# Gathered attention: paired scores in row halves, values stationary in column halves, transposes and value products later

**Profiler page.** The page is one execution under the profiler, slowest core; times in us unless marked ns, Lnnn a source line. Parts: engine busy times, 40 slices in busy tenths (PEclk is TensorE's granted clock), DMA queues, the critical chain, the costliest instruction groups (busy, mean ns, idle before and its releaser), DMA issues. The chain is left out here.

```text
span 4950.7 us, 77232 instructions
## 1 busy us (share of the span) xinstructions
PE 4320.9 (87%) x27192; PEld 2662.4 (54%) x27192; DVE 3104.4 (63%) x6178; ACT 2535.9 (51%) x5404; POOL 1281.8 (26%) x1361
## 2 busy tenths in 40 slices
PE   3799999999999999999999999999998308999998
PEld 1355555555555555555555555555555207888887
DVE  3666666666666666666666666666663365666666
ACT  0455555555555555555555555555555413444443
POOL 1122222222222222222222222222221103444343
PEclk8899999999999999999999999999999759999998
DMA  3222211222111221122211222211200001222121
GB/s 108 74 69 72 65 61 61 65 67 68 62 61 61 66 70 61 61 71 72 65 61 61 64 69 66 64 61 61 63 23 18 6 21 60 75 75 75 61 75 60
DMA packets 192660, 307.37 MB, mean 62 GB/s; under 512 B 40416, under 2 KB 80288, under 8 KB 192288
## 3 DMA queue, kind: packets, MB, share of 16 engines
q1 hardware_dynamic: 192288, 302.48, 19.4%
HBM read 182.52 MB, written 117.70 MB: 61 GB/s over the span
## 5 line engine op out<-in xcount | busy, mean ns | idle before, releaser
L643 DVE TENSOR_REDUCE nmax<-PS 128x2 f32<-128x1024 f32 x1024 | 1252.1, 1223 | 703.1 <-PE PS L895 702.6
L554 ACT ACTIVATE probs<-PS 128x1024 f32<-128x1024 f32 x1024 | 1048.6, 1024 | 563.1 <-PE PS L882 559.8
L510 POOL TENSOR_TENSOR pl_own<-pl_own,recl 128x768 f32<-128x768 f32 x192 | 281.8, 1468 | 1164.1 <-DVE recl L705 1164.1
L882 PE MATMUL PS<-qs,ks 50*128 50x512 f32 x2048 | 516.5, 501 | 28.5 <-ACT probs L554 25.3
L749 PE MATMUL PS<-probs,vx 128*17 128x512 f32 x4096 | 540.3, 599 | 0.0
L895 PE MATMUL PS<-ks,qs 48*128 48x512 f32 x2048 | 441.4, 426 | 66.5 <-DVE nmax L643 47.7
L542 ACT ACTIVATE pl_own<-PS,nml 128x256 f32<-128x256 f32 (+1 forms) x768 | 337.9, 451 | 118.2 <-DVE nml L654 69.4
L882 PEld LDWEIGHTS PS<-qs,ks 50*128 50x128 f32 x2048 | 192.1, 184 | 361.5 <-issue 253.7
L857 PEld LDWEIGHTS PS<-qk,vl 128*64 128x64 f32 x2560 | 186.9, 136 | 192.7 <-ACT qk L594 170.5
L857 PE MATMUL PS<-qk,vl 128*64 128x256 f32 (+3 forms) x2560 | 223.0, 319 | 74.5 <-ACT qk L594 74.1
L196 PE MATMUL PS<-xlT,wl 128*128 128x512 f32 x512 | 226.3, 442 | 68.5 <-DVE xlT L711 68.5
(11 more groups left out here) (231 smaller groups left out, 8958.4 us busy)
## 6 DMA issues: line engine op xcount, KB each, us to landing
parts_d<-parts SPq DMA_DIRECT2D x256, 256.0 KB, 2.0
qs<-parts_d SPq DMA_DIRECT2D x768, 64.0 KB, 2.2
ks<-parts_d SPq DMA_DIRECT2D x768, 64.0 KB, 2.2
xT_s<-in_xT_dram SPq DMA_DIRECT2D x32, 512.0 KB, 3.7
xn<-in_x_dram SPq DMA_DIRECT2D x32, 512.0 KB, 3.8
norm_d<-xn SPq DMA_DIRECT2D x32, 512.0 KB, 2.6
light_d<-x SPq DMA_DIRECT2D x32, 512.0 KB, 3.1
norm<-norm_d SPq DMA_DIRECT2D x32, 512.0 KB, 4.8
```

The lines of the kernel that those rows point to most:

```text
L510: nc.gpsimd.tensor_tensor(wide, wide, recl[:, h, 0:3].rearrange("p (j a) -> p j a", a=1) .broadcast_to([P, 3, 2 * P]), ALU.mult).then_inc( ...
L554: nc.scalar.activation(probs[:, 2 * (n % 3):2 * (n % 3) + 2, :], PS[:, 2:4, :], ACT.Exp).then_inc(s_p, 1)
L643: nc.vector.reduce_max(top[:, u // 2 % 4, u % 2, :], PS[:, 0:2, :], AX.X, negate=True).then_inc(s_max, 1)
L882: ins = nc.tensor.matmul(PS[:, 2 + a, :], ks[par][rows, slot, t * P:(t + 1) * P], qs[par][rows, slot, :], start=True, stop=True)
```

**Old kernel.**

- time, median of 3: 4965.06 us (4962.95 to 4969.4)
- profiled execution: 4952.39 us, its span 4950.7 us
- PE, DVE, ACT, POOL busy, whole span: 87%, 63%, 51%, 26%
- stretch 4200 to 4800 us (in the gathered attention): PE 571.95, DVE 409.98, ACT 253.62, POOL 250.66 us, granted clock 1.00
- copies of a gathered tile: ACT `xq` 369 ns, ACT `xkv` 469 ns, then DVE `xkv` (below)

**Computes.**

```python
def heavy_attn(xq, ctx, scores_kv, gamma, Wq, Wkv, Wout, null_kv):
    xq = _rms(xq, gamma); ctx = _rms(ctx, gamma)
    q = (xq @ Wq.T).reshape(b, -1, H, DH).transpose(0, 2, 1, 3)
    kv = (ctx @ Wkv.T).reshape(b, -1, H, 2 * DH).transpose(0, 2, 1, 3)
    k, v = (kv[..., :DH], kv[..., DH:])
    v = v * scores_kv[:, None, :, None]
    k = jnp.concatenate([nk, k], axis=2); v = jnp.concatenate([nv, v], axis=2)
    attn = jax.nn.softmax(jnp.einsum('bhid,bhjd->bhij', q, k) * SCALE, axis=-1)
    o = jnp.einsum('bhij,bhjd->bhid', attn, v)
    return o.transpose(0, 2, 1, 3).reshape(b, -1, H * DH) @ Wout.T
...
heavy = heavy_attn(xq, xkv, skv, gamma, Wq, Wkv, Wout_h, null_kv) * sq[..., None]
out = jnp.broadcast_to(null_q[None, None, :], (b, n, d)).at[br, iq].set(heavy)
return out + light            # and a layer norm of x + this outside
```

**Change tried.** Two heads' scores are issued as a pair, their passes taking turns between rows 0 to 63 and 64 to 127, into two banks. The exponential also gives the sum of the weights, and VectorE divides the weights by it before they are transposed, two heads to a tile of four transposes. The value product has the values as its stationary operand and puts two heads in the upper and lower 64 output partitions, which gives the output transposed; the transposes of the output and the 65th column go. The null key's share is added in the output projection as one more product, of the transposed null weights with a matrix made once. Transposes stand three steps behind their scores, value products one step further, half of them in the next phase. The normalized output is written by ScalarE in place of VectorE.

```diff
 HEAVY_TILES = (
-    ("ga 0 gather", "S 0 heads", "S 1 heads", "skv 0 gather", "ga 1 gather", "T 0 heads", "S 2 heads"),
-    ("T 1 heads", "S 3 heads", "O 0 heads", "oT 0 final"),
-    ("T 2 heads", "S 4 heads", "q 0 gather", "O 1 heads", "hv 0 final"),
-    ("T 3 heads", "S 5 heads", "k 0 gather", "O 2 heads"),
-    ("T 4 heads", "S 6 heads", "sc 0 final", "O 3 heads", "sc 1 final"),
-    ("T 5 heads", "S 7 heads", "k 1 gather", "O 4 heads"),
-    ("T 6 heads", "v 0 gather", "O 5 heads"),
-    ("T 7 heads", "O 6 heads", "v 1 gather", "O 7 heads"),
+    ("S 0 heads", "S 1 heads", "ga 0 gather", "O 2 final"),
+    ("T 3 final", "skv 0 gather", "ga 1 gather"),
+    ("S 2 heads", "S 3 heads", "q 0 gather", "O 3 final", "nT 0 final"),
+    ("T 0 heads", "k 0 gather", "hv 0 final"),
+    ("S 4 heads", "S 5 heads", "O 0 heads", "sc 0 final"),
+    ("T 1 heads", "sc 1 final", "k 1 gather"),
+    ("S 6 heads", "S 7 heads", "v 0 gather", "O 1 heads"),
+    ("T 2 heads", "v 1 gather"),
 )
 HEAVY_TAKEN_BY = {"S": BY_ACT, "T": BY_ACT, "O": BY_DVE, "ga": BY_DVE, "skv": BY_DVE, "q": BY_DVE, "k": BY_DVE,
-                  "v": BY_ACT, "oT": BY_DVE, "hv": BY_DVE, "sc": BY_DVE}
-HEAVY_SPLIT = ("ga", "q", "k", "oT", "hv")
+                  "v": BY_ACT, "nT": BY_ACT, "hv": BY_DVE, "sc": BY_DVE}
+HEAVY_SPLIT = ("ga", "q", "k", "O", "hv")
...
+                    nc.vector.memset(nv_blk[:, :, :], 0.0).then_inc(h_zero, 1)
+                    nc.vector.memset(pn[:, :, :], 0.0).then_inc(h_zero, 1)
+                    dve.wait_ge(h_zero, 3)
                     dve.wait_ge(h_w, 16 * 7)
+                    for m in range(M2):
+                        for a in range(2):
+                            nc.vector.tensor_copy(nv_blk[D2 * a:D2 * (a + 1), m, 2 * m + a:2 * m + a + 1],
+                                                  nv_col[D2 * a:D2 * (a + 1), m:m + 1]).then_inc(h_blk, 1)
...
+                    dve.wait_ge(h_nw, 1)
+                    nc.vector.tensor_copy(nw[:, :], PS[:, 2, 0:E])
+
+                @block.tensor
+                def _(pe):
+                    pe.wait_ge(h_w, 16 * 7)
+                    pe.wait_ge(h_blk, H2)
+                    for m in range(M2):
+                        ins = nc.tensor.matmul(PS[:, 2, 0:E], nv_blk[:, m, :], w_in[2][:, m, :], start=m == 0, stop=m == M2 - 1)
+                    ins.then_inc(h_nw, 1)
...
-                                        elif kind == "oT":
-                                            ins = nc.scalar.activation(oaT[:, HI, :, :].rearrange("p m s -> p (m s)"), b, ACT.Copy)
+                                        elif kind == "O":
+                                            ins = nc.scalar.activation(oaT[:, HI, n, :], b[:, 0:NQ], ACT.Copy)
...
                                     if kind == "S":
                                         act.wait_ge(h_max, H2 * before(f, "heads") + n + 1)
                                         if n >= 4:
-                                            act.wait_ge(*taken(f, "O", n - 4))
+                                            act.wait_ge(h_full, full(f, "T", n // 2 - 2))
                                         elif had(f, "heads"):
-                                            act.wait_ge(*taken(f - 1, "O", n + 4))
-                                        ins = nc.scalar.activation(ph[:, n % 4, :], b[:, 0:NKV + 1], ACT.Exp, bias=nmh[:, n:n + 1])
+                                            act.wait_ge(h_full, full(f - 1, "T", 2) if n < 2 else full(f, "T", 3))
+                                        ins = nc.scalar.activation(ph[:, n % 4, :], b[:, 0:NKV + 1], ACT.Exp, bias=nmh[:, n:n + 1],
+                                                                   accum_out=sumh[:, n:n + 1])
                                     else:
                                         act.wait_ge(h_full, full(f, kind, n))
                                     if kind == "T":
-                                        ins = nc.scalar.activation(pTh[:, n % 4, :], b[:, 0:NKV], ACT.Copy)
+                                        ins = nc.scalar.activation(pTh[:, n % 2, :], b, ACT.Copy)
+                                    elif kind == "nT":
+                                        ins = nc.scalar.activation(pnT[:, :], b[:, 0:NQ], ACT.Copy)
                                     elif kind == "v":
                                         act.wait_ge(*taken(f, "skv"))
-                                        ins = nc.scalar.activation(vh[:, 1 - par, n, :, 0:D2], b.rearrange("p (h d) -> p h d", d=D2),
-                                                                   ACT.Copy, scale=skv[:, n:n + 1])
+                                        ins = nc.scalar.activation(vh[:, 1 - par, n, :], b, ACT.Copy, scale=skv[:, n:n + 1])
                                     ins.then_inc(h_act, 1)
+                                if "final" in has and m == 7:
+                                    act.wait_ge(h_nmr, before(f, "final") + 1)
+                                    if before(f, "final", par):
+                                        act.wait_ge(h_out[par], 16 * before(f, "final", par))
+                                    for t in range(T):
+                                        nc.scalar.activation(outb[:, par, t, :], sums[:, t, :], ACT.Identity, bias=nmr[:, t:t + 1],
+                                                             scale=sc2[:, 1, t:t + 1]).then_inc(h_y, 1)
...
                         for f, (p, par, has) in enumerate(phases):
                             for m in range(H2):
+                                if "heads" in has and m % 2:
+
+                                    j = m // 2
+                                    done, pair = before(f, "heads"), slice(2 * j, 2 * j + 2)
+                                    dve.wait_ge(*taken(f, "S", 2 * j + 1))
+                                    link(nc.vector.reciprocal(rech[:, pair], sumh[:, pair]))
+                                    slots = slice(2 * (j % 2), 2 * (j % 2) + 2)
+                                    for r in range(2):
+                                        nc.vector.tensor_scalar(ph[:, slots.start + r, 0:NKV], ph[:, slots.start + r, 0:NKV],
+                                                                rech[:, 2 * j + r:2 * j + r + 1], None, ALU.mult).then_inc(h_div, 1)
+                                    if done > 1:
+                                        dve.wait_ge(h_full, full(f - 1, "nT", 0))
+                                    nc.vector.tensor_tensor(pn[:, par, pair], ph[:, slots, NKV:NKV + 1].rearrange("p h a -> p (h a)"),
+                                                            rech[:, pair], ALU.mult).then_inc(h_div, 1)
...
                                     dve.wait_ge(h_full, full(f, kind, n))
                                     if kind == "O":
-
-                                        ins = nc.vector.scalar_tensor_tensor(out=ou[:, n, :], in0=nv_b[:, n, :],
-                                                                             scalar=ph[:, n % 4, NKV:NKV + 1], in1=b[:, 0:W2H],
-                                                                             op0=ALU.mult, op1=ALU.add)
+                                        dve.wait_ge(h_hi, high(f, kind, n))
+                                        ins = nc.vector.tensor_tensor(oaT[:, LO, n, :], b[:, 0:NQ], oaT[:, HI, n, :], ALU.subtract)
...
                                     elif kind == "sc":
                                         if n == 0:
                                             dve.wait_ge(h_base, before(f, "final") + 1)
+                                            if before(f, "final"):
+                                                dve.wait_ge(h_y, T * before(f, "final"))
...
-                                if "final" in has and m == 4:
+                                if "final" in has and m == 5:
                                     dve.wait_ge(*taken(f, "sc", 1))
...
-                                if "heads" in has and m == 5:
...
-                                if "final" in has and m == 6:
+                                if "final" in has and m == 7:
                                     dve.wait_ge(h_rstd, before(f, "final") + 1)
-                                    if before(f, "final", par):
-                                        dve.wait_ge(h_out[par], 16 * before(f, "final", par))
-                                    for t in range(T):
-                                        nc.vector.tensor_scalar(outb[:, par, t, :], sums[:, t, :], mv2[:, t, 0:1], sc2[:, 1, t:t + 1],
-                                                                ALU.subtract, ALU.mult).then_inc(h_y, 1)
-                            if "heads" in has:
-                                dve.wait_ge(*taken(f, "O", 7))
-                                link(nc.vector.reciprocal(rech[:, :], ou[:, :, D2]))
-                                nc.vector.tensor_tensor(oa[:, :].rearrange("p (h d) -> p h d", d=D2), ou[:, :, 0:D2],
```

(85 more changed lines are left out.)

1 line of the change is left out of this document (removed).

**Predicted.** It took TensorE to bound the last stage. Its terms, 1.8 + 0.8 + 0.4 + 1.2 - 1.6 = 2.6 us a sequence, 83 us in all, less 5 for setup and a longer last phase, gave 4887 us, range 4845 to 4935.

**Effect.** The kernel now needs 1.1% more time.

The changed kernel takes 5020.36 us (5017.23 to 5021.95, 4 runs) where the kernel before takes 4964.85 us: 1.0106 times as long, 95% interval 1.009 to 1.0122. It is slower by 56 us; forecast were 78 us less. In the profiled executions (spans 5019.9 and 4950.7 us) the first gather starts at 4096.6 and 4095.1 us, so the loss lies behind it: 923 in place of 856 us, 2.1 us for each of 32 sequences.

The account below looks back on a forecast made before the run.

Parts of the forecast that it names:

- TensorE bounds the stage, so its passes count: Gathered attention, the last stage: TensorE, busy 572 of 600 us, sets the time through its passes, their pitch and few waits.
- VectorE and ScalarE, busy 68% and 42%, stay off the path: Gathered attention: both engines were to cost no time, though they gain scaling and output work.
- The savings in passes: TensorE, per sequence: value products 1.8 us, scores 0.8 us and transposes 0.4 us saved.
- scores in row halves: Scores of paired heads: a pair costs 0.9 us, so 0.8 us a sequence is saved, perhaps more.
- transposes in fours: Transposes of the weights on TensorE, grouped by four: another 0.4 us a sequence saved.
- value products in column halves: Value products on TensorE: 32 passes at 0.09 us, 2.9 in place of 4.7 us, 1.8 us a sequence saved.
- The waits for the last head: TensorE's waits on the last head's exponential and copy: they go, saving 1.2 us a sequence.
- The 0.7 us put down for the output projection and the scatter: Output projection and scatter follow their inputs closer: a loss of 0.7 us a sequence.
- The query projection behind the second gather: Only one score pair stands between, while two ScalarE copies and a VectorE one must finish: about 0.9 us of new wait.
- a way to the other side: In-order VectorE between exponential and transpose stalls TensorE about 3.3 us more a sequence at divisions and gathers: 4993 us, slower.
- Slower: Whole kernel: the outcome that the change makes it slower, chance 0.06.

**Why the prediction was wrong.**

The cause of the slowdown: in the new order each sequence's work closes a ring through the in-order queues of VectorE and ScalarE, with TensorE on it for about a third of the time (201 of 600 us), and that ring sets the pace. TensorE's saved passes became idle time, and behind its longest gap, 2.6 us as a mean, it runs at half clock. With 1.8 us of TensorE's value projection left out of each sequence the kernel still took 5020 us, 1.0116 of the kernel before where the changed kernel takes 1.0106. With VectorE's division cut to one column it took 4978 us (1.0039), with the layer norm's statistics and writes cut to 8 columns 4975 us (1.0023), with both 4951 us (0.997), under the 4963 us of the kernel before in the same job.

- "TensorE bounds the stage, so its passes count" held for the kernel before (572 us busy in 600) and not for the changed one (511). The failed step is the statement that VectorE and ScalarE, busy 68% and 42%, stay off the path. They are busy 62% and 49% now and yet on it: a share of busy time says nothing on the order in which a queue gives out its results. The chain of work that ended last had 187 us of VectorE and 52 of ScalarE in 600 us of the kernel before, and has 195 and 137 now.
- The savings in passes were forecast at 3.0 us a sequence and measured at 3.0, but that the sums agree is luck: scores in row halves gave 1.4 us (forecast 0.8), transposes in fours 0.9 (0.4), value products in column halves 0.7 (1.8). The last was overrated because the busy time of a group, 4.7 us, had been taken for its cost; from start to start the value products had held TensorE for 3.4 us. The scores were underrated because a pair was put at 0.9 us; it takes 0.56, and the trace of the kernel before already had one pair at that price (last section).
- The waits for the last head, 1.2 us, did go, but the transposes now wait 1.1 us for the division in their place. The 0.7 us put down for the output projection and the scatter did not come: neither waits.
- The query projection behind the second gather was seen as a new wait, of 0.9 us, from the three copies alone. It is 2.6 us. Ahead of those copies in ScalarE's queue stand the layer norm's output writes, 2.07 us behind a wait of 1.26 us for their bias, and the exponentials they delay; ahead of the last copy in VectorE's queue stands a division, 1.22 us long there. With the output writes given to GpSimd the wait was 0.9 us, the forecast size, and the kernel took 4990 us. So the term was rightly built and wrongly placed in time: it assumed idle queues.
- Not in the sum at all: behind the gap the granted clock is 0.50, and the projection's passes take 398 in place of 281 ns, 1.4 us a sequence. With the gap filled by passes on constants the projection ran at 275 ns again. That kernel gained about 14 us only, as the added passes held the projection back by 1.1 us and the gather's passes ran slower.
- Not in the sum either: VectorE's instructions that meet a GpSimd one. The division of a pair takes 0.62 us alone and 1.22 at the turn of a phase.
- The sum as it should have been: 3.0 saved against 2.9 more waits, 1.4 for the query projection at the lower clock and 0.6 for slower gather, value and output projections: 1.9 us a sequence lost, 61 us; by the medians 56.
- The prediction named a way to the other side, VectorE between exponential and transpose stalling TensorE at divisions and gathers, and it is a part of what came. It was given 4993 us, 27 less than measured, and had neither ScalarE's output writes nor the clock. Slower was given a chance of 0.06, too little for queues that had not been followed.

**What to carry to other kernels.**

Before an order of tiles is changed, follow one round of it through every in-order queue, not only through the engine that is busiest: ask for each new wait what stands in the producer's queue ahead of the result, and put short work that others wait for (maxima, copies of a gather) before long work that nobody waits for (statistics, output writes). A gap of under 3 us in TensorE cost this kernel its length and half of it again, since the passes behind it ran at half clock. A test for who bounds is cheap: leave some passes out and see whether the time moves. It speaks for these passes only, so take them from the place that is in question.

**What the runs showed of the hardware.**

A VectorE instruction whose inputs all lie in SBUF can stand still until a GpSimd instruction ends, whatever its own size. In the kernel with the query projection moved behind the output projection, which took 5049 us (timeline, start and us):

```profile
4318.27 2.37 POOL L1210 TENSOR_TENSOR nsplit<-norm,nsplit 128x1024 fp32r<-128x1024 f32 x1
4318.39 2.27 DVE L1349 TENSOR_TENSOR scol<-scoreT,scol 128x4 fp32r<-128x4 f32 x1
```

A subtraction over 4 columns, 0.16 us in the changed kernel, takes 2.27 us and ends with GpSimd's, at 4320.66 against 4320.64. The first of the two instructions of the division does the same in the changed kernel, where GpSimd's addition runs from 4419.52 to 4421.88:

```profile
4419.52 2.36 POOL L1202 TENSOR_TENSOR base<-base,light 128x1024 f32<-128x1024 f32 x1
...
4421.08 1.22 DVE L1294 TENSOR_SCALAR ph<-ph,rech 128x256 f32<-128x256 f32 x2
```

The pair takes 1.22 us, 0.6 more than alone. The Trainium skill (SBUF — State Buffer, "Who interferes with whom") has this as an exclusive lock on a port pair that VectorE and GpSimd share: a VectorE instruction in a mode that uses both ports, or one with two SBUF inputs beside a GpSimd instruction that reads SBUF, waits for the whole GpSimd instruction if that came first. The traces agree where GpSimd runs one of its long `TENSOR_TENSOR`, with 2.27 and 2.04 us measured, and instructions with an input in PSUM are not held there: in the kernel before the maxima took 0.42 us beside it, as alone. The traces differ for GpSimd's `TENSOR_SCALAR` (L1200), which reads SBUF too: the product `pn` of two SBUF tiles started in it 32 times in the changed kernel, with 0.39 us of it left as a mean, and took 0.15 us, as alone. In a tuned order such meetings come and go with any shift, and took back part of the gain in three runs: the one just named, the one with the output written by GpSimd (4990 us), and the one with the layer norm on 8 columns (4975 us).

Row halves do work at the same time. A pair of heads, six passes of 64 rows and 258 columns, holds TensorE for 0.56 us in the changed kernel; one head, three passes, held it for 0.55 us before:

```profile
4403.31 0.62 PE L1399 MATMUL PS<-kh,qh 64*128 64x258 f32 x6
4403.87 0.66 PE L1419 MATMUL PS<-pTh,vh 128*64 128x128 f32 x8
```

The passes need not take turns for that. In the kernel before heads 0 and 1 stood next to each other in the list, the three passes of one issued before the three of the other, and they too ran as a pair. Their first passes start together (x2), and the six hold TensorE from 4417.49 to 4418.05, 0.56 us:

```profile
4417.49 0.39 PE L196 MATMUL PS<-kh,qh 64*128 64x258 f32 x2
...
4418.05 1.05 PE L1393 MATMUL PS<-scol,oh 128*128 128x2 f32 x8
```

The exponential with a sum adds an instruction of 195 ns to each head on ScalarE, 49.9 us in the run (`ACTIVATION_READ_ACCUMULATOR`), part of which overlaps its neighbours.
